# FFN blocks done tile by tile with own PSUM banks, x halves interleaved, and the rounding of h shared out anew

## The diff under test

Both FFNs work tile by tile in h, with separate PSUM banks for gate and up of each tile. The two halves of x are interleaved on VectorE, with waits for the one value an operation needs (`put`, `till`) in place of a wait after each; ScalarE forms the magnitude for x too. In the first FFN, GpSimd rounds tiles 0 and 1 of h, VectorE tiles 2 and 3, and GpSimd does the last multiply of tile 2; in the second, VectorE rounds both tiles and GpSimd does the last multiply of tile 0. The zeroing of `f_hq`'s padding goes to GpSimd. Down products and residuals are per tile (tiles 0 and 1 of the first FFN share one residual), and the statistics for the second attention are taken ahead of the barrier, tile by tile. The counts of filler matmuls change. The removed bodies of `fp4_pe`, `fp4_act`, `fp4_dve` and `fp4_pool` are those printed above; the diff shows their new ones.

```diff
+    def put(self, ins):
+        ins.then_inc(self.sem, 1)
+        self.n += 1
+        return self.n
+    def till(self, value):
+        self.e.wait_ge(self.sem, value)
...
+        def ln_tiles(e, src, tiles):
+            for t in tiles:
+                last = e.bn_stats(st[:, t, :], src[:, t, :])
+            return last
+
         def ln_stats(e, ch, l, src, tiles):
-            for t in range(tiles):
-                last = e.bn_stats(st[:, t, :], src[:, t, :])
-            last.then_inc(s_st, 1)
+            if l != 4:
+                ln_tiles(e, src, range(tiles)).then_inc(s_st, 1)
...
-        WARM_LN, WARM_COPY, WARM_TOP8, WARM_QUANT, WARM_H, WARM_STEP = 3, 4, 5, (22, 14), (28, 10), 3
+        WARM_LN, WARM_COPY, WARM_TOP8, WARM_QUANT, WARM_H, WARM_STEP = 3, 4, 5, (20, 13), (6, 9, 10), 3
...
+        FT = (TB, TO)
         CLAMP = 1.25 * 2.0 ** 22
+        NB4 = I4 // BLK
+        GATE_BANK, UP_BANK, DOWN_BANK = (2, 3, 0, 1), (4, 5, 6, 7), ((2, 2, 3, 0), (6, 7))
+        def f_tile(r, k):
+            return TB * r + k
+        def x_pair(r, p):
+            nt = FT[r] // 2
+            v = xn[:, nt * p:nt * p + nt, :].rearrange("p t d -> p (t d)")
+            n = nt * D
+            return v, [w[:, p, 0:n] for w in (q_xs, q_e, q_m)], [w[:, p, 0:n // BLK] for w in (q_sc, q_ri)]
+        def h_buffer(buf, k):
+            n = buf.shape[2] // 2
+            return buf[:, k // 2, k % 2 * n:(k % 2 + 1) * n]
+        def h_product(k):
+            return PS[:, UP_BANK[k], 0:I4]
+        def h_gate(k):
+            return PS[:, GATE_BANK[k], 0:I4]
+        def h_magnitude(r, k):
+            return h_buffer(q_e, k) if rounds_on_pool(r, k) else h_gate(k)
+        def h_t_bank(k):
+            return 4 + k % 2
+        def rounds_on_pool(r, k):
+            return r == 0 and k < 2
+        def on_pool(r, k):
+            return k < FT[r] - 1
+        def pool_tiles(r, k):
+            return (FT[0] - 1) * r + k + 1
+        def rounded_by_dve(r, k):
+            return (TB - 2) * r + k + 1 - (2 if r == 0 else 0)
         def fp4_pe(e, r):
+            nt = FT[r] // 2
+            def x_t(p):
                 n = 2 * r + p
                 e.wait_ge(s_qx, n + 1)
+                if r == 0:
+                    at(e, s_fxT, n)
                 for k in range(nt):
+                    last = e.transpose(PS[:, p * r, k * P:(k + 1) * P], xn[:, nt * p + k, :], ident[:, :])
                 last.then_inc(s_fxt, 1)
+            def product(k, half):
+                e.wait_ge(s_fxT, 2 * r + k // nt + 1)
+                e.matmul((h_gate, h_product)[half](k), xT[:, k * P:(k + 1) * P], wgu[:, half * I4:(half + 1) * I4],
+                         start=True, stop=True).then_inc((s_ga, s_up)[half], 1)
+            def h_t(k):
+                i = f_tile(r, k)
+                if on_pool(r, k):
+                    e.wait_ge(s_qhp, pool_tiles(r, k))
+                else:
+                    e.wait_ge(s_qhd, r + 1)
+                at(e, s_hqT, i - 1)
+                for c in range(3):
+                    last = e.transpose(PS[:, h_t_bank(k), c * P:(c + 1) * P], h_buffer(f_hq4, k)[:, c * P:(c + 1) * P], ident[:, :])
+                last.then_inc(s_tph, 1)
+            def down(k):
+                e.wait_ge(s_hqT, f_tile(r, k) + 1)
+                bank = DOWN_BANK[r][k]
+                cols = k * P if r == 0 and k == 1 else 0
+                for c in range(3):
+                    last = e.matmul(PS[:, bank, cols:cols + D], f_hT[:, k // 2, k % 2, c, :], wd[:, c, :],
+                                    start=(c == 0), stop=(c == 2), skip_group_check=True)
                 last.then_inc(s_dn, 1)
             keep_warm(e, 6, WARM_QUANT[r])
+            x_t(0)
+            if r == 0:
+                keep_warm(e, 6, WARM_COPY - 1)
+                product(0, 0)
+                product(0, 1)
+                x_t(1)
+                for k in range(1, TB):
+                    product(k, 0)
+                    product(k, 1)
+                for k in range(2):
+                    e.wait_ge(s_hx, f_tile(r, k) + 1)
+                    keep_warm(e, h_t_bank(k), WARM_H[k])
+                    h_t(k)
+                down(0)
+                down(1)
+                h_t(2)
+                keep_warm(e, 6, 2)
+                h_t(3)
+                down(2)
+                down(3)
+            else:
+                x_t(1)
+                keep_warm(e, 6, 2)
+                for k in range(TO):
+                    product(k, 0)
+                    product(k, 1)
+                keep_warm(e, 1, WARM_H[2])
+                h_t(0)
+                keep_warm(e, 1, 2)
+                down(0)
+                h_t(1)
+                down(1)
         def fp4_act(e, r, l):
+            nt = FT[r] // 2
+            ln_act(e, l, FT[r])
+            def x_magnitude(p):
+                xs, mag, t = x_pair(r, p)[1]
+                e.wait_ge(s_xx, 2 * r + p + 1)
+                e.activation(mag, xs, ACT.Abs, scale=2.0 ** 22 - 2.0).then_inc(s_xa, 1)
+            def x_t(p):
+                e.wait_ge(s_fxt, 2 * r + p + 1)
+                e.activation(xT[:, nt * p * P:nt * (p + 1) * P], PS[:, p * r, 0:nt * P], ACT.Copy).then_inc(s_fxT, 1)
+            def silu(k):
+                e.wait_ge(s_ga, f_tile(r, k) + 1)
+                e.activation(h_buffer(f_sg4, k), h_gate(k), ACT.Silu).then_inc(s_sg, 1)
+            def magnitude(k):
+                e.wait_ge(s_hx, f_tile(r, k) + 1)
+                e.activation(h_magnitude(r, k), h_buffer(q_xs, k), ACT.Abs, scale=2.0 ** 22 - 2.0).then_inc(s_ha, 1)
+            def h_t(k):
+                e.wait_ge(s_tph, f_tile(r, k) + 1)
+                e.activation(f_hT[:, k // 2, k % 2, :, :].rearrange("p c m -> p (c m)"), PS[:, h_t_bank(k), 0:I4P], ACT.Copy).then_inc(s_hqT, 1)
+            x_magnitude(0)
+            x_magnitude(1)
+            x_t(0)
             if r == 0:
+                silu(0)
+                x_t(1)
+                silu(1)
+                magnitude(0)
+                silu(2)
+                magnitude(1)
+                silu(3)
+                h_t(0)
+                magnitude(2)
+                magnitude(3)
+                h_t(1)
+                h_t(2)
+                h_t(3)
                 ln_table(e, 4)
+            else:
+                x_t(1)
+                silu(0)
+                silu(1)
+                magnitude(0)
+                magnitude(1)
+                h_t(0)
+                h_t(1)
         def fp4_dve(e, ch, r, l, src_x):
+            nt = FT[r] // 2
+            def x_apply(p):
+                ln_apply(e, src_x, range(nt * p, nt * p + nt))
+            def x_max(p):
+                v, bufs, (sc, ri) = x_pair(r, p)
+                e.wait_ge(s_xn, XN_BEFORE[l] + nt * (p + 1))
+                return ch.put(e.tensor_reduce(sc, blocks(v), AX.X, ALU.max, apply_absolute_value=True))
...
+            def x_scaled(p, inverse):
+                v, (xs, mag, t), (sc, ri) = x_pair(r, p)
+                ch.till(inverse)
+                e.scalar_tensor_tensor(blocks(xs), blocks(v), 2.0 ** -22 - 1.0, bc(ri, ri.shape[-1]), ALU.mult, ALU.mult).then_inc(s_xx, 1)
+            def x_sum(p):
+                xs, mag, t = x_pair(r, p)[1]
+                e.wait_ge(s_xx, 2 * r + p + 1)
+                e.wait_ge(s_xa, 2 * r + p + 1)
+                return ch.put(e.scalar_tensor_tensor(t, mag, CLAMP, xs, ALU.max, ALU.add))
+            def x_round(p, total):
+                xs, mag, t = x_pair(r, p)[1]
+                ch.till(total)
+                return ch.put(e.scalar_tensor_tensor(xs, mag, CLAMP, t, ALU.max, ALU.subtract))
+            def x_done(p, rounded):
+                v, (xs, mag, t), (sc, ri) = x_pair(r, p)
+                ch.till(rounded)
+                e.tensor_tensor(blocks(v), blocks(xs), bc(sc, sc.shape[-1]), ALU.mult).then_inc(s_qx, 1)
+            def h_prod(k):
+                i = f_tile(r, k)
+                e.wait_ge(s_sg, i + 1)
+                e.wait_ge(s_up, i + 1)
+                e.tensor_tensor(h_product(k), h_buffer(f_sg4, k), h_product(k), ALU.mult).then_inc(s_hm, 1)
...
+            def h_scaled(k, inverse):
+                ch.till(inverse)
+                e.scalar_tensor_tensor(blocks(h_buffer(q_xs, k)), blocks(h_product(k)), 2.0 ** -22 - 1.0, bc(h_scales(k)[1], NB4),
+                                       ALU.mult, ALU.mult).then_inc(s_hx, 1)
+            def h_sum(k):
+                e.wait_ge(s_hx, f_tile(r, k) + 1)
+                e.wait_ge(s_ha, f_tile(r, k) + 1)
+                return ch.put(e.scalar_tensor_tensor(h_buffer(q_m, k), h_magnitude(r, k), CLAMP, h_buffer(q_xs, k), ALU.max, ALU.add))
+            def h_round(k, total):
+                ch.till(total)
+                dst = h_buffer(q_xs, k) if on_pool(r, k) else h_product(k)
+                e.scalar_tensor_tensor(dst, h_magnitude(r, k), CLAMP, h_buffer(q_m, k), ALU.max, ALU.subtract).then_inc(s_hr, 1)
+            def h_done(k):
```

(188 more changed lines are left out.)

## The program it belongs to

```python
BLOCK = 16; H, I = 128, 352
def fp4_quant_dequant(x):            # per block of 16 in the last dim
    scale = max(max(abs(xb)) / 6.0, 1e-12)
    idx = searchsorted([0.25,0.75,1.25,1.75,2.5,3.5,5.0], abs(xb / scale))
    return GRID[idx] * sign(xb) * scale   # GRID 0,.5,1,1.5,2,3,4,6
def fp4_linear(x, w):
    return einsum('bsk,nk->bsn', fp4_quant_dequant(x), fp4_quant_dequant(w))
def ffn(x):
    h = silu(fp4_linear(x, w_gate)) * fp4_linear(x, w_up)
    return fp4_linear(h, w_down)
x = x + 0.5 * ffn(layernorm(x))      # before and after the second attention
```

## Baseline

| | before |
|---|---|
| median of 3 runs | 320.46 us (320.39 to 341.88) |
| the profiled execution | 323.44 us, span of its slowest core 321.7 us |
| spans of the eight cores | 318.6 to 321.7 us |
| busy PE / DVE / ACT / POOL | 283.9 / 206.4 / 192.2 / 71.8 us |
| first FFN, first statistics to last residual | 226.67 to 251.94 us in the trace |
| second FFN, first statistics to last residual | 302.52 to 319.71 us in the trace |

### Its profile

The page is one execution under the profiler, slowest core; times in us unless marked ns, Lnnn a source line. Parts: engine busy times, 40 slices in busy tenths (PEclk is TensorE's granted clock), DMA queues, the critical chain, the costliest instruction groups (busy, mean ns, idle before and its releaser), DMA issues.

```text
span 321.7 us, 6545 instructions; the slowest of 8 cores (318.6 to 321.7 us)
## 1 busy us (share of the span) xinstructions
PE 283.9 (88%) x2349; PEld 198.3 (62%) x2349; DVE 206.4 (64%) x622; ACT 192.2 (60%) x426; POOL 71.8 (22%) x78
## 2 busy tenths in 40 slices
PE   4846768699989999999999998999989898998875
PEld 1611336574665666666676775858869767765754
DVE  3492373248877859686754425883897468777594
ACT  4530793248797786968797764401422667999511
POOL 6000000006573443525240010000005223300012
PEclk9995558789999999999999999999999999999999
DMA  7999999800973649577599999930200000000000
GB/s 160 319 314 350 316 344 328 272 2 25 170 159 95 143 95 220 147 196 181 160 184 277 333 327 348 339 146 4 84 1 2 1 0 2 0 2 4 0 2 16
DMA packets 14614, 48.80 MB, mean 152 GB/s; under 512 B 2198, under 2 KB 4566, under 8 KB 10486
## 3 DMA queue, kind: packets, MB, share of 16 engines
q1 hardware_dynamic: 14390, 48.26, 51.9%
q10 hardware_dynamic: 192, 0.12, 0.2%
HBM read 37.23 MB, written 0.13 MB: 116 GB/s over the span
## 4 chain that ended last, share of the span: by engine, by line
PE 59%; DVE 13%; DMA 11%; SPq 7%; issue 4%; ACT 4%; POOL 1%; POOLq 0%; DVEq 0%; ACTq 0%
DMA W<-in_w 11%; PE PS L894 11%; PE PS L911 9%; PE PS L270 5%; SPq L1409 5%; PE PS L846 4%; PE PS L847 4%; PE PS L867 3%; PE PS L941 3%; PE PS L317 3%; PE PS L300 2%; SPq L1405 2%; PE PS L1026 2%; DVE SS L1181 2%; ACT scr L1050 2%
## 5 line engine op out<-in xcount | busy, mean ns | idle before, releaser
L1050 ACT ACTIVATE scr<-SS,nmax 128x512 f32<-128x512 f32 (+1 forms) x96 | 65.7, 685 | 9.3 <-DVE nmax L1181 9.2
L894 PE MATMUL PS<-ident,scr 128*128 128x128 f32 x352 | 55.2, 276 | 1.4 <-ACT scr L1050 0.6
L894 PEld LDWEIGHTS PS<-ident,scr 128*128 128x128 f32 x352 | 41.1, 140 | 24.2 <-issue 17.5
L270 PE MATMUL PS<-ident 128*128 128x128 f32 x344 | 47.4, 290 | 3.2 <-DVEq L220 1.6
L270 PEld LDWEIGHTS PS<-ident 128*128 128x128 f32 x344 | 44.5, 203 | 6.6 <-DVEq L220 2.1
L1181 DVE CUSTOM_DVE_ANT_0 SS<-PS,W 128x512 f32<-128x512 f32 x64 | 43.3, 677 | 0.9 <-PE PS L840 0.7
L1161 DVE RECIPROCAL rsum<-sums 128x1 f32<-128x1 f32 x96 | 15.4, 161 | 28.2 <-PE PS L847 14.8
L300 PE MATMUL PS<-W,mTm 128*8 128x256 f32 x256 | 18.7, 440 | 8.0 <-DMA W<-in_w 7.2
L317 PE MATMUL PS<-W,hTm 128*8 128x128 f32 x512 | 19.4, 311 | 7.1 <-DMA W<-in_w 6.6
L804 ACT ACTIVATE PT_even<-PS 128x512 f32<-128x512 f32 x32 | 19.0, 593 | 8.8 <-PE PS L894 8.7
L804 ACT ACTIVATE PT_odd<-PS 128x512 f32<-128x512 f32 x32 | 19.0, 593 | 8.6 <-PE PS L894 8.6
(11 more groups left out here) (242 smaller groups left out, 548.7 us busy)
## 6 DMA issues: line engine op xcount, KB each, us to landing
W<-in_w SPq DMA_DIRECT2D x32, 1024.0 KB, 16.5
KH_odd<-gat SPq DMA_DIRECT2D x16, 128.0 KB, 3.0
KL_odd<-low_bits SPq DMA_DIRECT2D x16, 128.0 KB, 3.5
wqkv<-in_wqkv SPq DMA_DIRECT2D x1, 1536.0 KB, 40.2
KH_even<-gat SPq DMA_DIRECT2D x12, 128.0 KB, 3.0
KL_even<-low_bits SPq DMA_DIRECT2D x12, 128.0 KB, 3.5
QS_odd<-scr SPq DMA_DIRECT2D x8, 128.0 KB, 3.9
QS_odd<-low_bits SPq DMA_DIRECT2D x8, 128.0 KB, 3.9
```

What stands on the lines that cost most here:

```text
L270: e.matmul(PS[:, bank, 0:P], ident[:, :], ident[:, :], start=True, stop=True)
L894: last = e.transpose(PS[:, 2 + u % 2, k * P:(k + 1) * P], PP[:, u % 4, k * P:(k + 1) * P], ident[:, :])
L1050: e.activation(PP[:, u % 4, 0:wd_], scaled(U)[:, 0:wd_], ACT.Exp, bias=nmax[:, u % 4:u % 4 + 1], scale=-1.0, accum_out=sums[:, u % 4:u % 4 ...
```

## Timing with the edit

The kernel now needs 1.0% more time.

The change made the kernel slower by 1%: 325.12 us (median of 4 runs, 324.51 to 347.08) against 321.41 us for the kernel before beside it, ratio 1.0102 with a 95% interval of 1.0056 to 1.0148, so about 3.3 us.

What follows compares the result with a forecast made beforehand. VectorE was taken to set the pace in both FFNs, with TensorE mostly running fillers there. The first FFN's -2.0 us and the second's +0.3 us gave 318.8 us, range 316.9 to 320.9.

Steps and rivals of the forecast that it cites:

- 2 us less: First FFN, net: the gain behind VectorE's end, less what GpSimd takes back, makes the stage 2 us shorter.
- the strongest way to the other side: Fewer fillers, TensorE idle some 3 us, clock at half through the next attention's start: about 5 us, 324 us; no separate chance.
- x would be done 1.5 us earlier: First FFN: with fewer VectorE steps and overlapping halves, x's second half ends near 235, 1.5 us earlier.
- GpSimd's end of tile 1: First FFN: GpSimd's two tiles of four passes start at about 239 and end near 246.6.
- the added pass, priced at 0.93 us: First FFN: each of GpSimd's four passes per tile of h was put at 0.93 us.
- let GpSimd take back "part" of the gain: First FFN: GpSimd's passes take back part of the estimated 2 to 2.5 us gain, leaving 2 us net.
- ends near 247.3: First FFN: VectorE finishes its work on h near 247.3, against 247.8 before.
- 0.3 us later: Second FFN: the last residual, at 319.42 before, ends 0.3 us later.
- The wait of product 0 for both halves: Second FFN: x is done 1.2 us earlier, but product 0 waits for both halves, so h starts about 0.5 us later.
- the start of h put 0.5 us later: Second FFN: h starts about 0.5 us later than 309.56.
- GpSimd no longer rounds beside VectorE: Second FFN: GpSimd stops rounding a tile of h beside VectorE; no size of its own was given.

## Afterwards

### Why the prediction was wrong

The prediction was 318.8 us, 2 us less for the first FFN and 0.3 us more for the second; it came out at 325.12 us, outside the range of 316.9 to 320.9.

**The main cause of the measured loss: TensorE's clock.** The change cuts the filler matmuls and rearranges the work, and TensorE stands idle up to 3 us ahead of the transposes of h in both FFNs, and 0.9 to 1.4 us around the transposes of x. In the second FFN, after such stretches, the granted clock fell from 1.00 to 0.50 while products and transposes that VectorE waits for had to run, and the stage took 19.3 to 21.2 us by core instead of 17.19. With nothing changed but filler matmuls put into the gaps, it took 18.22 us on every core at a clock of 1.00. Taking eight filler matmuls out of the kernel before made its own second FFN 18.2 to 19.3 us on the seven cores whose clock fell, and 17.18 us on the one whose clock held. The prediction named this as the strongest way to the other side: TensorE idle for some 3 us while it waits for GpSimd, its clock at half, and 5 us lost in the next attention, for 324 us. It gave that no place in the sum, and left 324 us outside its range. The failed step is there: it took the gaps for harmless unless the clock stayed low into the attention, and counted the fillers of the first FFN alone. The attention ran at 1.00 throughout; the cost fell in the FFNs themselves, 1.1 to 3.0 us in the second. In the first, the clock fell on six cores; five of them lost 0.3 us or less, and on the sixth the fillers at the lower clock held the transposes of tile 1 until 0.7 us after GpSimd was done with it, and the stage took 26.55 us, 1.1 us more than where the clock held.

**First FFN, "2 us less": wrong.** At a full clock it took 25.46 us against 25.43. That x would be done 1.5 us earlier held (1.9 us). Two terms behind it were mis-sized. GpSimd's end of tile 1 was put at 19.0 us into the stage (246.6 in the figures of before) and came at 19.9: it started 0.6 us later, and its two tiles took 7.9 us instead of 7.6, as the added pass, priced at 0.93 us, took 1.09. And a stage of 23.4 us left 4.4 us from there to the next variance step, where it took 5.5: TensorE does the transposes of tile 1, the down products of tiles 0 and 1 and only then the transposes of tiles 2 and 3, in this order, so the last residual ended 5.1 us after GpSimd's tile 1, whatever VectorE had ready. The two, 0.9 and 1.1 us, are the 2 us that did not come. The prediction let GpSimd take back "part" of the gain; it took all. Without one of GpSimd's four passes on the two tiles, and with the fillers fitted, the stage fell to 23.09 us, which shows that the gain was there and that GpSimd held it.

**VectorE "ends near 247.3", 19.7 us into the stage: 0.5 us too early.** It came at 20.2 us where the clock held. Two of its four steps on 22 columns took 0.5 and 0.77 us instead of 0.17, beside GpSimd, 0.9 us in all, and it waited 0.7 us for a magnitude that ScalarE does behind a copy.

**Attention: not in the sum, and 0.37 us slower.** Taking the statistics earlier moved the normalising onto GpSimd's memset; with the memset moved behind it, 0.27 us came back.

**Second FFN, "0.3 us later": right in sign, mis-sized.** The new order itself cost 1.03 us at a full clock. The wait of product 0 for both halves was named and the start of h put 0.5 us later; it came 0.70 us later. That GpSimd no longer rounds beside VectorE was named too and given no price: from the start of h to the end of the multiply that frees TensorE for tile 0 it is now 6.20 us instead of 5.86, 0.34 us more. The work behind that multiply takes the same 4.3 us, so both delays reach the end, where the prediction let 0.3 us of them arrive. With the product put ahead of the wait, h started 0.29 us before its old time, and the stage took 17.26 us against 18.22, 0.07 us above the old order.

Sum of the parts for core 7: 0.1 us in the first FFN, 0.4 in the attention, 1.0 for the order in the second FFN and 3.0 for its clock, 4.5 us; for core 4, 0.0 + 0.4 + 1.0 + 1.1 = 2.5 us. The measured 3.3 us of the slowest core lies between.

### What to carry to other kernels

Fillers belong to the schedule: when an order changes, list TensorE's idle stretches in the new one and fill each, since a stage that waits on TensorE pays for a fallen clock in every product behind the gap, and a count that was right for one releaser (here GpSimd with its pass of 1.09 us) delays the work when that releaser gets faster, here by 1.1 us a stage. Work given to GpSimd must be priced with all its passes and followed through to what TensorE, in its fixed order, does behind it. And where stages have the same length on every core, compare stage lengths, not totals: 0.1 us can be read there, while the totals of a kernel differ by 2 us from run to run.

### What the runs showed of the hardware that had not been expected

- Gaps of 3.18 and 3.19 us of TensorE in the same place left the clock at 1.00 on one core and at 0.50 on another. In the changed kernel the clock also fell on four cores after two short idle times, 1.4 and 0.9 us with 0.33 us of work between, and not on the other four. What sets one core apart from another there stays open. A fall is no fixed price of a gap, and a stage exposed to it varies from core to core, here by 1.9 us.
- A step of VectorE on 22 columns, 0.17 us by itself, ended in these traces when the GpSimd instruction beside it ended. In the kernel with more fillers, core 3:

```profile
238.88 0.93 POOL L901 TENSOR_TENSOR q_m<-q_e,q_xs 128x352 f32<-128x352 f32 x1
...
239.32 0.52 DVE L797 TENSOR_SCALAR q_sc<-q_sc 128x22 f32<-128x22 f32 x1
...
240.89 0.78 POOL L905 TENSOR_TENSOR f_hq<-q_xs,q_sc 128x352 f32<-128x352 f32 x1
...
240.94 0.77 DVE L797 TENSOR_SCALAR q_sc<-q_sc 128x22 f32<-128x22 f32 x1
```

GpSimd's two end at 239.81 and 241.67 us, VectorE's at 239.84 and 241.71. With one of GpSimd's passes left out and the fillers fitted (core 0), the same two steps took 0.33 and 0.65 us, and each again ended 0.04 us after GpSimd's instruction. VectorE's reductions and products from PSUM beside them keep their 0.52 us. The Trainium skill, page "SBUF — State Buffer", section "Who interferes with whom", says that a VectorE instruction in a two-port performance mode contends with GpSimd for a shared pair of ports, and that the one that comes second "fully blocks". The trace agrees for these two steps, and for the first of the four normalising steps over the memset: it took 0.90 us instead of 0.34 and ended 0.09 us after the memset. That these steps run in such a mode no view here shows.
